# Audio tower block on 8 cores: conv weight products on VectorE, first loads in one queue, gating as single entries, new engine orders

**Trace summary.** How to read it: one execution, slowest core, us unless ns; L and a number is a source line. 1 busy time by engine, 2 the same in 40 slices (tenths; PEclk the granted TensorE clock), 3 DMA queues, 4 the chain that set the end, 5 groups by cost and what they waited for, 6 DMA issues and landing times.

```text
span 243.6 us, 2747 instructions; the slowest of 8 cores (238.4 to 243.6 us)
## 1 busy us (share of the span) xinstructions
PE 186.9 (77%) x786; PEld 87.5 (36%) x786; DVE 198.1 (81%) x272; ACT 165.3 (68%) x283; POOL 122.1 (50%) x54
## 2 busy tenths in 40 slices
PE   0878996378869959944795784748899989996993
PEld 0853442123335413411252332312255343453633
DVE  0770479999999999999999999999999999008041
ACT  2216899999987999873488579952698326493630
POOL 0300000399966786767578665576469953500000
PEclk9986999589989995985598897955999997996898
DMA  6800044967894865595297585179005000170000
GB/s 129 250 0 0 0 111 121 213 112 176 207 205 84 178 151 129 131 202 114 68 206 166 126 162 93 32 161 187 0 2 117 12 1 1 24 136 3 0 16 16
DMA packets 18872, 24.61 MB, mean 101 GB/s; under 512 B 2430, under 2 KB 18218, under 8 KB 18858
## 3 DMA queue, kind: packets, MB, share of 16 engines
q1 hardware_dynamic: 18570, 24.28, 47.1%
q10 hardware_dynamic: 288, 0.16, 0.2%
HBM read 22.29 MB, written 2.15 MB: 100 GB/s over the span
## 4 chain that ended last, share of the span: by engine, by line
DVE 43%; issue 25%; PE 22%; DMA 7%; ACT 1%; DVEq 0%; SPq 0%
DVE states L1002 22%; PE ps_job L511 18%; DVE ps_b L988 14%; DMA spread_w<-bc_scratch 4%; DVE x_or_prod L904 2%; DVE h L846 2%; DMA x_or_prod<-in_x 2%; PE ps_du L511 2%; PE ps_b L511 2%; DVE yz L1013 1%; DMA bc_scratch<-weight_t 1%; DVE stats L849 0%; ACT h L710 0%; ACT weight_t L791 0%; DVE x_or_prod L917 0%
## 5 line engine op out<-in xcount | busy, mean ns | idle before, releaser
L1069 POOL TENSOR_TENSOR states<-states,bcrep 128x1500 f32<-128x1500 f32 (+1 forms) x32 | 106.1, 3322 | 72.6 <-DVE states L1002 36.3
L1002 DVE TENSOR_TENSOR_SCAN states<-dec,ps_b 128x750 f32<-128x750 f32 x64 | 107.0, 1701 | 0.0
L818 ACT ACTIVATE dec<-drep,decay 128x374 f32<-128x374 f32 x112 | 57.7, 599 | 12.8 <-DVE states L1002 12.8
L988 DVE TENSOR_TENSOR ps_b<-ps_du,bcrep 128x750 f32<-128x750 f32 x64 | 57.6, 932 | 0.3 <-PE ps_du L511 0.3
L511 PE MATMUL ps_du<-du,w_sel_d 128*128 128x375 f32 x64 | 30.1, 555 | 19.3 <-DVE ps_b L988 19.2
L689 ACT ACT_TABLE_LOAD x34 | 43.6, 1283 | 1.3 <-PEq L1092 0.7
L511 PE MATMUL ps_job<-eun,w_w 128*128 128x375 f32 x52 | 24.7, 590 | 5.6 <-DVE logits L939 2.6
L695 ACT ACTIVATE hidden<-ps_job,w_cols 128x375 f32<-128x375 f32 x26 | 14.7, 572 | 15.8 <-PE ps_job L511 15.6
L511 PE MATMUL ps_job<-states,w_sum_n 128*32 128x375 f32 x256 | 24.7, 530 | 0.7 <-POOL states L1069 0.5
L511 PEld LDWEIGHTS ps_du<-du,w_sel_d 128*128 128x128 f32 x64 | 11.3, 205 | 34.1 <-issue 31.7
L511 PE MATMUL ps_job<-un,w_conv_rep 128*128 128x375 f32 x32 | 13.1, 546 | 4.4 <-DVE un L879 2.2
(11 more groups left out here) (132 smaller groups left out, 219.1 us busy)
## 6 DMA issues: line engine op xcount, KB each, us to landing
bcrep<-bc_scratch SPq DMA_DIRECT2D x28, 375.0 KB, 7.0
drep<-delta_scratch SPq DMA_DIRECT2D x28, 187.5 KB, 4.4
spread_w<-bc_scratch SPq DMA_DIRECT2D x6, 375.0 KB, 7.1
delta_scratch<-delta SPq DMA_DIRECT2D x7, 187.5 KB, 3.6
x_or_prod<-in_x SPq DMA_DIRECT2D x2, 375.0 KB, 5.6
bcrep<-bc_scratch SPq DMA_DIRECT2D x4, 187.5 KB, 4.4
w_w<-in_w SPq DMA_DIRECT2D x1, 512.0 KB, 3.7
bc_scratch<-bc SPq DMA_DIRECT2D x8, 46.9 KB, 3.6
```

Of the source, the lines that this page charges most:

```text
L818: ins = act.activation(dec[:, step % DEC_SLOTS, k * T + 1:k * T + T], drep[:, n % 2, g, seg(r)], ACT.Exp, scale=decay[:, 1, at:at + 1])
L988: v.tensor_tensor(ps_b[:, part].rearrange("p (a b) -> p a b", b=T), ps_du[:, step % 2, 0:T].unsqueeze(1).to_broadcast([P, NG // 2, T]), bc ...
L1002: v.tensor_tensor_scan(states[:, step % ST_SLOTS].rearrange(flat)[:, part][:, order], dec[:, step % DEC_SLOTS, r + i * half:r + i * half + ...
L1069: g.tensor_tensor(states[:, step % ST_SLOTS, part], states[:, step % ST_SLOTS, part], bcrep[:, n % 2, 1, part], ALU.mult)\
```

**Old kernel.**

| what | value |
|---|---|
| time, median of 3 runs | 244.99 us (244.63 to 245.48) |
| the profiled execution, slowest core | span 243.6 us, cores 238.4 to 243.6 us |
| busy share | PE 77%, DVE 81%, ACT 68%, POOL 50% |
| busy time | PE 186.9, DVE 198.1, ACT 165.3, POOL 122.1 us |
| mean granted TensorE clock on that core | 0.862 of full speed |
| chain that ended last, by engine | DVE 43%, issue 25%, PE 22%, DMA 7%, ACT 1% |
| VectorE's first product of the scan starts | 34.84 us |
| VectorE's waits over the span, longest | 8.7 and 8.2 us in the tail, 5.6 and 5.8 us in the head |

**Reference program.**

```python
h = tok(x)                      # depthwise conv, 5 taps, stride 2; norm over the whole clip; PReLU
h = h + 0.5 * (mamba_f(ln(h)) + reverse(mamba_b(ln(reverse(h)))))
h = h + moe(ln(h))              # 8 experts, the two best per token, exact gelu
# mamba: xz = u @ in_w.T; x = silu(causal conv4(x)); dt, B, C = split(x @ xproj_w.T)
#        delta = softplus(dt @ dt_w.T + dt_b)
#        h_t = exp(delta_t * A) * h_{t-1} + delta_t * x_t * B_t; y_t = sum_n h_t * C_t
#        out = ((y + x * D) * silu(z)) @ out_w.T
# moe:   probs = softmax(x @ gate_w + gate_b); the two best; sum of w_e * (gelu(x @ W1_e + b1_e) @ W2_e + b2_e)
```

**Change tried.** The product that makes the weights of the causal convolution goes from GpSimd to VectorE, with a semaphore for each direction. The load of `twin` goes from ScalarE's DMA queue into SyncE's, behind `average`. Each gating operation becomes an entry of VectorE's list. The lists of all engines and the order of the DMAs are new (shown: those ahead of the first step in full, of the rest the ends).

```diff
 BEFORE = {
-    'pe': [('warm', 15), ... 11 warm in all ..., ('mean', 0), ('warm', 11), ('wdt',), ('warm', 13), ('warm', 9),
-        ('warm', 1), ('warm', 16), ('mean', 1), ('gvar', 0), ('warm', 0), ('gvar', 1), ('cen', 0), ('cen', 1),
-        ('var', 0), ('var', 1), ('x', 0), ('x', 1), ('z', 0), ('brep', 2), ('dt', 1), ('dt', 0), ('bc', 0),
-        ('brep', 1), ('brep', 3), ('spread', 0), ('spread', 3), ('brep', 0), ('du', 0), ('x', 2)],
-    'act': [('conv', 0), ('conv', 1), ('gvar', 0), ('wdt',), ('gvar', 1), ('cen', 0), ('cen', 1), ('var', 0),
-        ('half wo',), ('var', 1), ('x', 0), ('x', 1), ('z', 0), ('dt', 1), ('dt', 0), ('bc', 0), ('spread', 0),
-        ('spread', 3), ('x', 2), ('spread', 1)],
+    'pe': [('warm', 34), ... 5 warm in all ..., ('wdt',), ('warm', 61), ('warm', 12),
+        ('mean', 0), ... 10 warm ..., ('mean', 1), ('gvar', 0), ('warm', 17), ('gvar', 1), ('warm', 75),
+        ('cen', 0), ('cen', 1), ('var', 0), ('var', 1), ('x', 0), ('x', 1), ('z', 0), ('brep', 2), ('dt', 1),
+        ('dt', 0), ('bc', 0)],
+    'act': [('conv', 0), ('conv', 1), ('wdt',), ('gvar', 0), ('gvar', 1), ('cen', 0), ('cen', 1), ('var', 0),
+        ('var', 1), ('x', 0), ('x', 1), ('z', 0), ('dt', 1), ('dt', 0), ('bc', 0), ('spread', 0), ('spread', 3),
+        ('cen', 2), ('spread', 1), ('cen', 3)],
-    'dve': [('conv', 0), ('conv', 1), ('mean', 0), ('mean', 1), ('prelu', 0), ('un', 0), ('un', 1), ('brep', 2),
-        ('prelu', 1), ('brep', 1), ('du', 0), ('brep', 3), ('du', 1), ('brep', 0)],
+    'dve': [('conv', 0), ('mean', 0), ('conv', 1), ('mean', 1), ('prelu', 0), ('prelu', 1), ('conv_w', 0),
+        ('conv_w', 1), ('un', 0), ('un', 1), ('brep', 2), ('brep', 1), ('du', 0), ('du', 1), ('brep', 3), ('brep', 0)],
 }
 BESIDE = {
     'pe': {
-        0: [('du', 1), ('spread', 2), ('spread', 1)],
-        1: [('cen', 2)],
+        0: [('brep', 1), ('brep', 3), ('brep', 0), ('spread', 0), ('du', 0), ('spread', 3), ('cen', 3), ('cen', 2),
+            ('spread', 1), ('du', 1)],
+        2: [('spread', 2), ('x', 2), ('dt', 2)],
...
-        31: [('hid', 2, 5), ('sum', 7), ('trans', 2), ('out', 3), ('late',), ('hid', 2, 0), ('ecen', 3),
-            ('hid', 2, 7), ('base', 1), ('evar', 3), ('exp', 2, 0), ('exp', 2, 1), ('exp', 2, 2), ('exp', 2, 3),
-            ('hid', 3, 3), ('hid', 3, 4), ('logit', 3), ('hid', 3, 0), ('hid', 3, 6), ('hid', 3, 5), ('hid', 3, 7),
-            ('trans', 3), ('hid', 3, 2), ('hid', 3, 1), ('base', 2), ('spr', 3, 2), ('spr', 3, 1), ('spr', 3, 0),
-            ('exp', 3, 0), ('exp', 3, 1), ('exp', 3, 2), ('spr', 3, 3), ('exp', 3, 3), ('base', 3)],
+        31: [('hid', 2, 6), ('hid', 2, 1), ('hid', 2, 2), ('exp', 1, 0), ('hid', 2, 4), ('exp', 1, 2), ('late',),
+            ('hid', 2, 5), ('sum', 7), ('trans', 2), ('out', 3), ('hid', 2, 7), ('hid', 2, 0), ('ecen', 3),
+            ('base', 1), ('evar', 3), ('exp', 2, 0), ('exp', 2, 2), ('exp', 2, 1), ('logit', 3), ('hid', 3, 4),
+            ('hid', 3, 5), ('hid', 3, 0), ('exp', 2, 3), ('hid', 3, 7), ('hid', 3, 2), ('hid', 3, 1), ('hid', 3, 3),
+            ('trans', 3), ('base', 2), ('spr', 3, 0), ('spr', 3, 2), ('spr', 3, 1), ('exp', 3, 0), ('exp', 3, 2),
+            ('exp', 3, 1), ('hid', 3, 6), ('spr', 3, 3), ('exp', 3, 3), ('base', 3)],
     'act': {
...
-        31: [('ecen', 3), ('hid', 2, 0), ('hid', 2, 7), ('result', 1), ('evar', 3), ('hid', 3, 3), ('exps', 3),
+        31: [('hid', 2, 5), ('trans', 2), ('add', 3), ('hid', 2, 7), ('hid', 2, 0), ('ecen', 3), ('evar', 3),
+            ('result', 1), ('exps', 3), ('hid', 3, 4), ('hid', 3, 0), ('hid', 3, 5), ('hid', 3, 3), ('hid', 3, 2),
...
     'dve': {
...
-        (32, 0): [('gating', 2), ('prod', 1, 2), ('gate', 7), ('eun', 3), ('prod', 2, 1), ('prod', 2, 2),
-            ('prod', 2, 0), ('gather', 2, 0), ('prod', 2, 3), ('gather', 2, 1), ('gating', 3), ('gather', 2, 2),
-            ('prod', 3, 0), ('prod', 3, 1), ('gather', 3, 0), ('prod', 3, 2), ('gather', 3, 1), ('gather', 3, 2),
-            ('prod', 3, 3)],
+        (32, 0): [('gating', 2, 6), ... 2, 7 to 2, 12 ..., ('prod', 1, 2), ('gate', 7), ('eun', 3), ('gating', 3, 0),
+            ... 3, 1 to 3, 6 ..., ('prod', 2, 0), ('prod', 2, 2), ('gating', 3, 7), ('prod', 2, 1), ('gating', 3, 8),
+            ('gating', 3, 9), ('gather', 2, 0), ('gating', 3, 10), ('gating', 3, 11), ('gather', 2, 1),
+            ('gating', 3, 12), ('gather', 2, 2), ('prod', 2, 3), ('prod', 3, 0), ('prod', 3, 2), ('prod', 3, 1),
+            ('gather', 3, 0), ('gather', 3, 1), ('gather', 3, 2), ('prod', 3, 3)],
...
-GATING_AT = {0: (76, 86), 1: (101, 107), 2: (125, 136)}
-GATING_POINT = (0, 1, 1, 1, 2, 2, 3, 3, 3, 0, 1, 1, 2)
...
-            for name in ("average", "wx", "conv_rep", "xdt", "dtw", "wbc"):
+            for name in ("average", "twin", "wx", "conv_rep", "xdt", "dtw", "wbc"):
...
-                    pe.wait_ge(conv_ready, 2)
+                    pe.wait_ge(conv_ready[r], 1)
...
-            for name in ("cols", "twin"):
-                act.dma_start(w[name][:], d[name]).then_inc(loaded[name], 16)
+            act.dma_start(w["cols"][:], d["cols"]).then_inc(loaded["cols"], 16)
...
+                elif kind == "conv_w":
+                    wait_loaded(v, "wx", "conv_rep")
+                    v.tensor_tensor(conv_w[:, n], w["wx"][:, n].unsqueeze(1).to_broadcast([P, 2, DIN]), conv_w[:, n], ALU.mult)\
+                     .then_inc(conv_ready[n], 1)
...
-            wait_loaded(g, "wx", "conv_rep")
-            for r in range(2):
-                g.tensor_tensor(conv_w[:, r], w["wx"][:, r].unsqueeze(1).to_broadcast([P, 2, DIN]), conv_w[:, r], ALU.mult)\
-                 .then_inc(conv_ready, 1)
```

More of the change, by code:

```diff
@@ L67 @@
 BEFORE = {
-    'pe': [('warm', 15), ('warm', 4), ('warm', 14), ('warm', 3), ('warm', 10), ('warm', 7), ('warm', 2), ('warm', 6),
-        ('warm', 5), ('warm', 12), ('warm', 8), ('mean', 0), ('warm', 11), ('wdt',), ('warm', 13), ('warm', 9),
-        ('warm', 1), ('warm', 16), ('mean', 1), ('gvar', 0), ('warm', 0), ('gvar', 1), ('cen', 0), ('cen', 1),
-        ('var', 0), ('var', 1), ('x', 0), ('x', 1), ('z', 0), ('brep', 2), ('dt', 1), ('dt', 0), ('bc', 0),
-        ('brep', 1), ('brep', 3), ('spread', 0), ('spread', 3), ('brep', 0), ('du', 0), ('x', 2)],
-    'act': [('conv', 0), ('conv', 1), ('gvar', 0), ('wdt',), ('gvar', 1), ('cen', 0), ('cen', 1), ('var', 0),
-        ('half wo',), ('var', 1), ('x', 0), ('x', 1), ('z', 0), ('dt', 1), ('dt', 0), ('bc', 0), ('spread', 0),
-        ('spread', 3), ('x', 2), ('spread', 1)],
+    'pe': [('warm', 34), ('warm', 82), ('warm', 31), ('warm', 1), ('warm', 57), ('wdt',), ('warm', 61), ('warm', 12),
+        ('mean', 0), ('warm', 19), ('warm', 62), ('warm', 92), ('warm', 83), ('warm', 3), ('warm', 68), ('warm', 59),
+        ('warm', 8), ('warm', 96), ('warm', 91), ('mean', 1), ('gvar', 0), ('warm', 17), ('gvar', 1), ('warm', 75),
+        ('cen', 0), ('cen', 1), ('var', 0), ('var', 1), ('x', 0), ('x', 1), ('z', 0), ('brep', 2), ('dt', 1),
[3 more added lines that the diff above has]
+        ('cen', 2), ('spread', 1), ('cen', 3)],
     'pool': [],
-    'dve': [('conv', 0), ('conv', 1), ('mean', 0), ('mean', 1), ('prelu', 0), ('un', 0), ('un', 1), ('brep', 2),
-        ('prelu', 1), ('brep', 1), ('du', 0), ('brep', 3), ('du', 1), ('brep', 0)],
+    'dve': [('conv', 0), ('mean', 0), ('conv', 1), ('mean', 1), ('prelu', 0), ('prelu', 1), ('conv_w', 0),
+        ('conv_w', 1), ('un', 0), ('un', 1), ('brep', 2), ('brep', 1), ('du', 0), ('du', 1), ('brep', 3), ('brep', 0)],
 }
@@ new lines @@
+        2: [('spread', 2), ('x', 2), ('dt', 2)],
+        3: [('x', 3)],
+        4: [('z', 2)],
+        5: [('z', 3), ('dt', 3), ('bc', 1), ('var', 2), ('sum', 0), ('var', 3)],
+        6: [('z', 5), ('x', 6)],
+        7: [('z', 1)],
+        8: [('z', 6), ('x', 4), ('sum', 1), ('z', 7)],
+        9: [('x', 7), ('x', 5), ('dt', 4), ('z', 4), ('dt', 5)],
+        11: [('bc', 2)],
+        12: [('out', 0)],
+        13: [('dt', 7), ('sum', 2), ('ecen', 0)],
+        15: [('dt', 6), ('evar', 0), ('bc', 3)],
@@ new lines @@
+        16: [('hid', 0, 3)],
+        17: [('sum', 3), ('logit', 0)],
+        18: [('hid', 0, 0), ('out', 1)],
+        20: [('hid', 0, 1), ('ecen', 1), ('hid', 0, 4), ('hid', 0, 6)],
+        21: [('hid', 0, 5), ('sum', 4)],
+        22: [('hid', 0, 2), ('evar', 1), ('hid', 0, 7), ('trans', 0)],
+        24: [('exp', 0, 3), ('logit', 1)],
+        25: [('sum', 5), ('exp', 0, 1)],
+        26: [('exp', 0, 0), ('out', 2), ('hid', 1, 4), ('exp', 0, 2), ('hid', 1, 0), ('hid', 1, 7)],
+        28: [('hid', 1, 6), ('hid', 1, 5), ('ecen', 2), ('trans', 1), ('hid', 1, 3), ('hid', 1, 1), ('base', 0)],
@@ new lines @@
+        29: [('evar', 2), ('hid', 1, 2)],
+        30: [('sum', 6), ('hid', 2, 3), ('logit', 2), ('exp', 1, 1), ('exp', 1, 3)],
+        31: [('hid', 2, 6), ('hid', 2, 1), ('hid', 2, 2), ('exp', 1, 0), ('hid', 2, 4), ('exp', 1, 2), ('late',),
```

(107 more changed lines are left out.)

**Forecast.** The prediction took VectorE to bound the kernel over its scan steps, so only head and tail counted: 244.99 + 0.1 - 1.8, about 243.3 us, with a range of 240.3 to 246.3.

**After the run.** Change in run time: +1.9%.

| what | before | after |
|---|---|---|
| time, median of 4 runs each on one chip | 245.24 us (244.63 to 245.52) | 250.11 us (249.65 to 251.1) |
| ratio, 95% interval | | 1.0194 [1.0156, 1.0232]: slower, by 1.6 to 2.3% |
| span of the profiled execution, slowest core | 243.6 us | 248.3 us |
| first product of the scan starts, median of 8 cores | 35.2 us | 34.4 us |
| from it to the end of the last scan, median | 169.2 us | 178.2 us |

The last three lines are worked out from the two traces, core by core. The tail became shorter by 3.1 us and the head by 0.8, but the scan stage became longer by 9.0 us. Times are medians without two slow executions at lower clocks (249.38 us of the first experiment and 252.06 us of the last).

A forecast was written before the change was run, and what follows sets the result against it.

The forecast's parts named there:

- A new order can only cost there: Scan steps: the change takes no work from them, so only head and tail count; no term in the sum.
- VectorE would be without gaps in the scans: Scan steps: VectorE is busy almost without a gap from 35 to 203 us.
- the prediction's rival: Scan steps starved by new ScalarE and TensorE orders, or full 1.5 us mean cost, and no tail gain: 247 us; slower 0.22.
- Head, forecast +0.1 us: Before the first scan: later first PReLU against one spread pair fewer and freer first loads, +0.1 us.
- All three terms: Head: first PReLU 1.0 us later, 0.75 us back from one spread pair fewer, 0.2 us from first loads.
- the first mean now stands ahead of the second convolution: Head: VectorE waits up to 0.9 us and the second mean's matmul is exposed; first PReLU about 1.0 us later.
- One replication by matmul fewer ahead of the first scan: Head: one `spread` matmul pair leaves the place ahead of the first `du`, giving 0.75 us back.
- first loads without a rival queue: Head: the first loads, with no competing queue, may give 0.2 us.
- The weight products: Head: two operations go to a VectorE gap ahead of the first `un`, not near the path.
- Tail, forecast -1.8 us: After the last scan: last clip's gating runs about 3.5 us sooner, in the wait for spread weights; -1.8 us.
- half of that would count: Tail: TensorE has hidden layers to work through there anyway, so half the earlier gating counts, -1.8 us.
- The sum: Whole kernel: 244.99 + 0.1 - 1.8, about 243.3 us.

The follow-up runs named there:

- the first experiment: Three small gating operations moved to places just after GpSimd's product ends, against the changed kernel; 245.48 us, ratio 1.003 to the kernel before.
- the last: All thirteen gating operations of the last clip put back behind clip 2's products, against the changed kernel with three operations moved; 248.28 us, ratio 1.017.

**Why the prediction was wrong.**

**Main cause.** The change made the kernel slower by 4.9 us (245.24 to 250.11), where 243.3 was forecast, because three VectorE operations of the expert gating, each on at most 24 elements per partition, came to stand at places where GpSimd runs its 3.35 us product of the states. They are a subtraction and a masking with both inputs in SBUF, and a copy within SBUF. There they wait until that product ends and take up to 2.78 us in place of 0.16, on the engine that bounds the stage. With only those three entries moved to places where GpSimd has just ended, the changed kernel took 245.48 us, 1.003 [1.0002, 1.0058] of before. With two of them moved the other way in the kernel before, that took 250.53 us, 1.0221 of what it took without. With one input of the masking in PSUM, at the same place, it took 0.17 us beside the running GpSimd product, and the changed kernel 246.54 us.

The failed step of the prediction is that the change takes no work from the scan steps and that "A new order can only cost there", after which the sum held no term for the scan stage: it was put at 0 and measured +9.0 us at the median of the cores. I treated the gating entries as 0.16 us wherever they stand. The kernel before had such operations at harmless places: on core 0 the subtraction began at 134.64 us, as GpSimd's product ended at 134.65. The trace ahead of the change showed a GpSimd product of 3.34 to 3.44 us in 31 of the 32 steps, and the full diff, of which only a part is shown, has the subtraction as `(20, 0): [('gating', 0, 4)]`, directly behind a step's first product and so inside such a GpSimd product. Both were there to be read.

The Trainium skill states the rule, in "SBUF — State Buffer", section "Who interferes with whom": a VectorE instruction with two SBUF inputs contends with a GpSimd instruction that reads SBUF, and the later one blocks fully until the first ends. The traces agree: 2.77 us, ending 0.03 us after GpSimd, for two SBUF inputs, and 0.17 us for one. Of copies the same section says that they can contend too, in modes that use two ports; here a copy from SBUF to SBUF of 6 elements took 0.8 to 2.3 us at such a place.

**VectorE would be without gaps in the scans.** This missed too, by less. With the three operations moved, the scan stage was still 173.0 us at the median against 169.2 before; idle stretches over 0.15 us on VectorE made 3.5 us at the median, against 0.1 before. That the new orders starve VectorE was the prediction's rival, at 247 us; it is real, but not the main cause. One candidate, the read of B and C of unit 5, which the new order issued at 123 to 129 us in place of 119 to 120, was put back early: the wait at its step (1.7 to 2.1 us on four cores) vanished, but all eight then waited 0.9 to 2.5 us at the norm behind it, and the kernel took 246.55 us, no better than 245.48. On the slowest core with the three operations moved, the idle stretches made 6.3 us: 2.1 at that read's step, 1.6 at step 8 behind the DMA that replicates B and C, 1.2 at step 26 behind the DMA of the spread weights, and 0.9 and 0.5 behind TensorE. One more candidate stands in the traces and was not tried: ScalarE loads a table for its functions 31 times in the scan stage where it did 25 times before, at 1.28 us each, and is busy there for 138.7 us in place of 129.2; the wait at the norm is one for ScalarE. Which of the new orders holds the stage back stays open.

**Head, forecast +0.1 us.** Measured -0.8 us at the median of the cores (first product at 35.2, then 34.4 us), and +0.12 us between the two slowest cores. All three terms had the right sign and were too small. That the first mean now stands ahead of the second convolution was to cost 1.0 us up to the first PReLU: from ScalarE's first operation on the input to that PReLU's scale it went from 9.6 to 10.9 us at the median, so it cost 1.3. One replication by matmul fewer ahead of the first scan was to give back 0.75: from the first `un` to the first product it went from 11.4 to 10.5 us. That first loads without a rival queue give 0.2 us was put without a source; ScalarE's first operation on the input began at 6.93 us before and at 5.81 after, so 1.1 us sooner. All four experiments on the changed kernel show 5.8 to 5.9, the one on the kernel before 6.7. No run separates the load of `twin` from the rest of the new orders there. The weight products took 0.75 us for two inside an idle stretch of VectorE, and cost nothing.

**Tail, forecast -1.8 us.** The sign was right and the size too small: -3.1 us at the median, -6.4 us on core 6, which was the slowest before. The reason given was that the last clip's gating would run about 3.5 us sooner, in VectorE's wait for the spread weights, and half of that would count. At the median it began 17.65 us after the last scan before and 12.76 after, so 4.9 us sooner, but ended only 2.7 us sooner. With it put back behind the products, the tail grew by 1.0 us at the median; the other 2.1 us came with the rest of the new orders, for which the sum had no term. In the timed runs that kernel took 248.28 us against 245.48, so 2.8 us more, though the ratio to before was wide there, 1.017 [1.0088, 1.0252]. What I had left out goes with TensorE's clock: in the kernel before, the last stretch of core 6 had a mean granted clock of 0.80 (its two levels are 1.2 and 2.4 GHz), and 66 matmul records were busy for 17.68 us; core 4, at 0.96, spent 12.41 us on 59. After the change the last 16.3 us stood at 0.92 and 0.97 on the two slowest cores. With the gating put back, one core of eight fell to 0.82 and its tail to 38.2 us in length, against 34.0 to 34.6 on the others. I had counted only the waits. Why the clock falls on one core and not on another no run shows.

**The sum.** At the medians: -0.8 in the head, +9.0 in the scans, -3.1 in the tail make +5.1 us, and +4.9 were measured. Of the 9.0, 5.5 are the three operations and 2.4 are longer idle stretches; the last 1 us is in pieces too small to name. The time is that of the slowest core, and there the parts are larger: core 6 before (34.84 us of head, 169.15 of scans, 39.56 of tail) against core 3 after (34.96, 180.29, 33.03) makes +0.1, +11.1 and -6.5 us. Of those 11.1, 4.7 are the three operations and 5.6 idle stretches. The two are not independent: a late first product of step 20 and the blocked subtraction behind it both run out at the end of the same GpSimd product, 2.67 to 2.84 us together on every core. Without the three operations the rest of the change comes nearly out even, at 1.003: what the tail gave, the scan stage took.

**What to carry to other kernels.**

When small VectorE operations are slotted between large ones, look at what GpSimd does at that moment: one that reads two tensors from SBUF, and here also a copy within SBUF, costs as long as GpSimd's running one still takes, whatever its size. Place it just after GpSimd's end, or give it one input in PSUM. When an automatic or hand-made order is laid out anew, compare the durations of the same instructions in the two traces first: if a count stays and its busy time grows, as 167.90 to 174.18 us for the same 183 instructions here, the engine may be waiting inside its instructions, where no idle time shows.

**What the runs showed of the hardware.**

- The block counts as busy time. On VectorE the profile showed the same 183 instructions in the scan stage both times, 167.90 us busy before and 174.18 after; the views of waits say nothing of it.
- Operations that passed beside a GpSimd product unharmed: `max` (0.15 us), `match_replace` (0.14 us) and `tensor_reduce` (0.17 us) on SBUF inputs, and all that read one input from PSUM (the products of the scan steps, 0.91 to 0.95 us inside and outside). Inside a GpSimd product of 3.35 us these were as fast as alone. The first three read one tensor from SBUF each, the blocked subtraction and masking two.
- VectorE's blocked operations did not slow GpSimd: its product stayed at 3.35 us.
